# Placing a key tile's sums directly behind its weighted values in a four-layer network on one core

## What was changed

A step `sums` now has the same position as the step `values` of its key tile and follows it in the list, so TensorE issues the sixteen products one after the other. The positions of scores, maxima, denominators taken out of PSUM and the row products move a little, as do those of many steps of the other blocks. The lag of the DMA queue's steps becomes 7.4. Products, sizes, buffers and their number stay as they are.

```diff
--- before.py
+++ after.py
@@ -187,8 +187,8 @@
 
 
 
-KEY = dict(score=(-0.18, 0.01, 0.25, 0.39), values=(0.18,), sums=(0.55,), max=(0.73,),
-           take=(0.58, 1.04, 0.79, 1.66, 2.08), row=(-1.39, -1.01), ahead=(2,))
+KEY = dict(score=(-0.18, -0.05, 0.31, 0.39), values=(0.12,), max=(0.48,), take=(0.52, 1.16, 0.85, 1.72, 2.2),
+           row=(-1.57, -1.07), ahead=(2.25,))
 
 
 def attention():
@@ -197,7 +197,7 @@
     for kk in range(KT * BATCH):
         b, k = divmod(kk, KT)
         out += [(kk + KEY["score"][j], ("scores", b, k, j)) for j in range(G)]
-        out += [(kk + 1 + KEY[name][0], (name, b, k)) for name in ("values", "sums")]
+        out += [(kk + 1 + KEY["values"][0], (name, b, k)) for name in ("values", "sums")]
     ahead = NT + KEY["ahead"][0] - KEY["max"][0]
     out += [(n / G - ahead, ("max", *divmod(n, MAXIMA))) for n in range(MU, MAXIMA * BATCH)]
     for n in range(GCS * BATCH):
@@ -221,25 +221,25 @@
 
 
 
-AT = dict(gru0=(-46.95, -43.2), gru1=(-43, -39.25), norm0=(-41.4, -38.65), norm1=(-38.75, -37), next=(-39.3, -37.05),
-          route=(-37.35, -34.05), fetch=(-37.6, -33.8), scatter=(-34, -30.25), experts=(-29.9, -20),
+AT = dict(gru0=(-46.95, -43.2), gru1=(-43, -39.25), norm0=(-41.65, -38.9), norm1=(-38.75, -37), next=(-39.8, -37.05),
+          route=(-37.35, -36.05), fetch=(-38, -34.85), scatter=(-34, -30.25), experts=(-29.9, -20),
           gather=(-19.15, -16.35), second0=(-17.05, -15.65), second1=(-15.9, -14.35), qkv=(-15.85, -9.95),
-          heads=(-14.75, -7.35), ogate0=(0.85, 3.15), ogate1=(4.1, 6.9), third0=(30.25, 34.15),
-          third1=(34.35, 36.75), route2=(36.25, 38.75), scatter2=(37.15, 45), fetch2=(43.15, 46.05),
-          experts2=(44.85, 56.85), gather2=(58.4, 62.4), fourth0=(61.9, 66.75), fourth1=(65.85, 68))
-SECOND = dict(gru0=(-34.9, -30.65), gru1=(-29, -24.75), norm0=(-25.75, -20.6), norm1=(-20.45, -16.55),
-              next=(-8.45, -7.15), route=(-17.1, -16.6), fetch=(-3.8, -0.95), scatter=(-14.35, -14.1),
-              experts=(-3.2, 10.25), gather=(13.6, 14), second0=(15.15, 16.5), second1=(15.7, 18.65),
-              qkv=(16.2, 21.95), heads=(17.4, 24.5), ogate0=(33.1, 34.05), ogate1=(33.65, 35.7))
-FIRST = dict(banks=(-18.35, 3.85), fetch0=(-73.9, -66.95), fetch1=(-50.25, -46.4), row=(-3.95, -2.95),
-             gru0=(-70.6, -62.15), norm0=(-63.15, -58.1), route0=(-57.5, -51.7), dense0=(-54.75, -39.55),
-             second0=(-39.5, -36), qkv0=(-36.45, -34.15), heads0=(-35.1, -30.1), max0=(-28.15, -15.8),
-             gru1=(-47.85, -43.85), norm1=(-41.25, -39.35), route1=(-38.9, -37.2), dense1=(-38.9, -22.9),
-             second1=(-22.05, -20.35), qkv1=(-19.65, -13.35), heads1=(-14.15, -8.35), max1=(-9, -3.7),
-             next=(-43.2, -37.35), pack0=(-43.05, -16.5), pack1=(1.35, 13.65))
-LAST = dict(third0=(18.1, 20.6), route0=(26.8, 31.4), fetch0=(20.15, 27.45), dense0=(32.55, 35.65),
-            fourth0=(40.05, 43.75), third1=(33.2, 34.5), route1=(34.35, 35.75), fetch1=(33.6, 34.3),
-            dense1=(36.85, 37.9), fourth1=(44.85, 51.05))
+          heads=(-13.75, -6.25), ogate0=(0.85, 3.15), ogate1=(4.1, 6.9), third0=(30.75, 34.65),
+          third1=(34.35, 36.75), route2=(36.25, 38.75), scatter2=(38.5, 42.35), fetch2=(43.15, 46.15),
+          experts2=(44.85, 56.85), gather2=(59, 61.9), fourth0=(61.8, 66.75), fourth1=(65.95, 68.1))
+SECOND = dict(gru0=(-34.9, -30.65), gru1=(-29, -24.75), norm0=(-25.75, -20.85), norm1=(-20.45, -16.55),
+              next=(-6.7, -5.65), route=(-17.1, -16.6), fetch=(-4.15, -0.55), scatter=(-13.45, -10.1),
+              experts=(-3.2, 10.25), gather=(11.2, 13), second0=(15.15, 16.4), second1=(15.7, 18.8),
+              qkv=(16.2, 21.95), heads=(17.4, 24.5), ogate0=(32.6, 36.05), ogate1=(36.5, 37.05))
+FIRST = dict(banks=(-18.1, 4), fetch0=(-76.9, -72.05), fetch1=(-50.25, -47.9), row=(-3.95, -2.95),
+             gru0=(-70.8, -61.5), norm0=(-61.8, -59), route0=(-57.5, -52.7), dense0=(-54.75, -39.55),
+             second0=(-39.5, -36.75), qkv0=(-36.45, -34.65), heads0=(-35, -30), max0=(-28.15, -15.9),
+             gru1=(-47.85, -43.85), norm1=(-41.25, -39.35), route1=(-38.05, -36.45), dense1=(-38.9, -22.9),
+             second1=(-22.05, -20.35), qkv1=(-19.55, -13.25), heads1=(-14, -10.35), max1=(-9.55, -4.1),
+             next=(-41.7, -33.85), pack0=(-43.2, -15.15), pack1=(1.1, 13.15))
+LAST = dict(third0=(20.05, 22.95), route0=(27.7, 29.8), fetch0=(20.3, 29.7), dense0=(32.05, 35.65),
+            fourth0=(40, 44.7), third1=(33.1, 34.4), route1=(34.35, 35.75), fetch1=(34.2, 35.8),
+            dense1=(37.25, 37.3), fourth1=(40.75, 48.8))
 
 
 def spaced(units, window, at=0, count=1, of=0):
@@ -321,7 +321,7 @@
 
 
 MAIN = ("scores", "values", "sums", "max", "row", "place", "take_out")
-LATER = dict(act=0, vec=0, pool=0, sp=4.4)
+LATER = dict(act=0, vec=0, pool=0, sp=7.4)
 LAGS = dict(vec=dict(up=0, evac=0), act=dict(up=0, evac=0))
```

## The program it belongs to

```python
H, KV, D = (8, 2, 32)
B, S, _ = hidden_states.shape          # 4, 1024, 128
G = H // KV                            # 4 query heads share a key head
...
qg4 = q.reshape(B, KV, G, S, D)
scores = jnp.einsum('bkgsd,bktd->bkgst', qg4, k) / jnp.sqrt(jnp.asarray(D, q.dtype))
attn = jax.nn.softmax(scores, axis=-1)
out = jnp.einsum('bkgst,bktd->bkgsd', attn, v)
out = out.reshape(B, H, S, D).transpose(0, 2, 1, 3).reshape(B, S, H * D)
out = out * jax.nn.silu(gate)
return out @ Wo
```

## Baseline

| what | before |
|---|---|
| median of 3 runs | 1197.09 us (1191.77 to 1198.0) |
| profiled execution, its own time | 1188.79 us |
| profiled span | 1186.9 us |
| TensorE busy | 1067.2 us (90%) |
| VectorE busy | 806.6 us (68%) |
| ScalarE busy | 617.6 us (52%) |
| GpSimd busy | 268.6 us (23%) |
| mean granted TensorE clock | 0.951 |
| share of TensorE in the chain that ended last | 60% |

### Its profile

The page is one execution under the profiler, slowest core; times in us unless marked ns, Lnnn a source line. Parts: engine busy times, 40 slices in busy tenths (PEclk is TensorE's granted clock), DMA queues, the critical chain, the costliest instruction groups (busy, mean ns, idle before and its releaser), DMA issues.

```text
span 1186.9 us, 18412 instructions
## 1 busy us (share of the span) xinstructions
PE 1067.2 (90%) x6234; PEld 617.6 (52%) x6234; DVE 806.6 (68%) x2081; ACT 617.6 (52%) x1316; POOL 268.6 (23%) x266
## 2 busy tenths in 40 slices
PE   2989956999999989998999889998999988999997
PEld 1555644766345446664565346664564433565475
DVE  4587875667788875675867886775657877564563
ACT  1346533454477544455766445445775544656543
POOL 2333315000500050315000650414004105001300
PEclk8899975999899999999999899999999999999999
DMA  4123202654100032554331233554331002344121
GB/s 123 40 65 117 88 18 71 205 164 141 41 1 1 18 116 69 155 160 144 93 93 49 61 118 89 170 156 135 85 104 45 17 9 81 111 132 134 46 78 30
DMA packets 96212, 106.07 MB, mean 89 GB/s; under 512 B 12400, under 2 KB 74744, under 8 KB 96120
## 3 DMA queue, kind: packets, MB, share of 16 engines
q1 hardware_dynamic: 89464, 92.18, 26.6%
q0 software_dynamic: 6144, 12.60, 3.6%
q10 hardware_dynamic: 512, 0.13, 0.1%
HBM read 84.29 MB, written 26.22 MB: 93 GB/s over the span
## 4 chain that ended last, share of the span: by engine, by line
PE 60%; DVE 16%; issue 9%; POOL 8%; ACT 4%; DMA 3%; SPq 0%; ACTq 0%; DVEq 0%; POOLq 0%
PE ps L771 7%; PE ps L718 7%; PE ps L800 6%; PE ps L663 6%; PE ps L811 6%; PE ps L787 6%; POOL y L1455 5%; PE ps L729 5%; PE ps L673 4%; DVE mpart L1345 4%; PE ps L755 3%; POOL xs_rows L1437 2%; DVE rden L1374 2%; ACT xt L879 2%; PE ps L738 1%
## 5 line engine op out<-in xcount | busy, mean ns | idle before, releaser
L1345 DVE TENSOR_REDUCE mpart<-ps 128x1 f32<-128x512 f32 x512 | 343.5, 685 | 148.2 <-PE ps L771 145.9
L999 ACT ACTIVATE prob<-ps 128x512 f32<-128x512 f32 x512 | 290.0, 596 | 203.9 <-PE ps L787 201.2
L771 PE MATMUL ps<-kT,qT 96*128 96x512 f32 x512 | 247.1, 487 | 17.2 <-DVE mpart L1345 16.6
L787 PE MATMUL ps<-qT,kT 97*128 97x512 f32 x512 | 203.4, 426 | 1.5 <-ACT prob L999 1.5
L771 PEld LDWEIGHTS ps<-kT,qT 96*128 96x128 f32 x512 | 100.0, 196 | 162.9 <-DVE mpart L1345 117.5
L1455 POOL DMA_INDIRECT y<-ys_rows,slot x96 | 91.8, 956 | 295.4 <-DMA ys_rows<-ys 160.0
L811 PE MATMUL ps<-prob,twos 128*32 128x512 f32 x1024 | 141.2, 624 | 0.0
L800 PE MATMUL ps<-prob,val 128*32 128x512 f32 x1024 | 139.8, 619 | 0.0
L1437 POOL DMA_INDIRECT xs_rows<-xt,slot x96 | 93.6, 975 | 187.7 <-DVE slot L1256 137.2
L718 PEld LDWEIGHTS ps<-xsT,w 128*128 128x128 f32 x828 | 109.0, 196 | 28.3 <-issue 22.8
L718 PE MATMUL ps<-xsT,w 128*128 128x128 f32 x828 | 114.8, 283 | 1.5 <-issue 0.7
(11 more groups left out here) (183 smaller groups left out, 1322.3 us busy)
## 6 DMA issues: line engine op xcount, KB each, us to landing
w<-packed SPq DMA_DIRECT2D x69, 384.0 KB, 3.7
w<-packed SPq DMA_DIRECT2D x69, 321.0 KB, 3.5
xs<-xs_rows SPq DMA_DIRECT2D x30, 256.0 KB, 4.5
ys_rows<-ys SPq DMA_DIRECT2D x30, 256.0 KB, 4.5
x_seq<-in_xT SPq DMA_DIRECT2D x4, 512.0 KB, 4.3
w<-in_up SPq DMA_DIRECT2D x16, 128.0 KB, 2.3
w<-in_gate_up SPq DMA_DIRECT2D x16, 128.0 KB, 2.4
w<-in_down SPq DMA_DIRECT2D x16, 128.0 KB, 2.7
```

The source lines that it names most:

```text
L771: pe.matmul(ps[:, to], qT[0:3 * HD, (b * GCS + m // MU) % NQS, j, t % TPC * P:(t % TPC + 1) * P], kT[0:3 * HD, b % 2, g, chunk(c)], start= ...
L787: pe.matmul(ps[:, to], kT[:, b % 2, group_and_chunk(gc)[0], t * P:(t + 1) * P], qT[:, (b * GCS + gc) % NQS, j], start=True, stop=True).the ...
L999: act.activation(prob[n % NP][:, j], ps[:, bank["score", n * G + j]], ACT.Exp, scale=SCALE)\
L1345: vec.tensor_reduce(mpart[:, g, j, t, c:c + 1], ps[:, bank["max", b, m]], AX.X, ALU.max)\
```

## Expected

TensorE was taken to bound the stretch from 330 us on. Saving 0.30 us in each of 127 key tiles gives 38 us; three quarters, 28 us, off the kernel before (1197.09 us) gives 1169 us, range 1155 to 1186 us.

## Timing with the edit

Change in run time: +1.6%.

| kernel | median | of runs | against the kernel before, with 95% interval |
|---|---|---|---|
| before | 1197.09 us | 1191.77 to 1198.0 | |
| changed | 1213.31 us | 1208.35 to 1218.35 | 1.0155 (1.0105 to 1.0205) |

The profiled execution of the changed kernel took 1218.35 us, with a span of 1216.4 us and a mean granted clock of 0.932; the other two had spans of 1206.4 and 1211.4 us at clocks of 0.95 and 0.934. So the kernel loses about 20 us even where its mean clock is near the 0.951 of before. The profiled execution of the kernel before was 8 us quicker than its median and that of the changed kernel 5 us slower, so the traces differ by 29.5 us and the medians by 16 us.

A forecast was written before the change was run, and what follows sets the result against it.

The forecast's parts named there:

- one such boundary: Per key tile on TensorE: sums directly behind values cut 3.32 us to 3.02 us, 0.30 us less.
- do not shrink: TensorE's idle 66 of 936 us, among others for row maxima and row products, would not shrink with a quicker TensorE.
- three quarters: Share of the saved TensorE time counted as reaching the end: 28 us, with nothing for stages before 250 us.
- 38 us forecast: TensorE time saved in the attention: 0.30 us per key tile over 127 key tiles.
- the moved steps: No cost was counted for them; the DMA queue's larger lag was said to change no order.
- the forecast gain: Whole kernel: 28 us less, to 1169 us; faster by over 0.5% with a chance of 0.88.
- The rival that was named: VectorE runs dry about 0.5 us per key tile during sixteen products, giving 1222 us; chance of slower 0.06.
- VectorE's busy share: From 330 us on, 58 to 74%, given with VectorE's other work in between as speaking against the slower outcome.

## Looking back

### Why the prediction was wrong

**What held.** The prediction priced a boundary between the products of full width and the groups of eight narrow ones, and took one such boundary away per key tile by putting the sums directly behind the values (the merge). In the key tiles near the end, where scores are nearly alone, the distances came out as priced: sums start 0.88 us after values, and the next product 0.98 us later.

**The step that failed.** It was said that TensorE's waits "do not shrink", and by that they were taken as fixed, so that three quarters of the 38 us forecast would reach the end. They did not stay, they grew by as much as the merge saved. The changed kernel and the same kernel with only the merge undone were both profiled at a mean clock of 0.932. TensorE is busy for 1070.8 instead of 1088.1 us and idle for 145.6 instead of 127.3 us: 17 us gained, 18 us lost. With only the merge made on the old positions, idle time grew by 40 us (119.7 to 159.8 us) and the kernel took 42 us more.

**A size that was off, and a term left out.** The saving was worked out for a key tile in which scores stand nearly alone and multiplied by 127. An estimate from the two traces on the new positions sets each distance between the starts of two products at full clock against a short one of its kind (the tenth percentile over all traces of this case). By it the work itself became shorter by about 26 us, not 38 us. And the prediction gave the moved steps no cost: without the merge they made the kernel 2.1% slower (1216.62 us, 1.0208, interval 1.0136 to 1.0281), about 25 us.

**The main cause: the merge gained nothing, because new waits of TensorE took what it saved.** On the old positions it costs 42 us, on the new ones nothing that can be measured, so that there the 25 us of the new positions are what is left. Nowhere did the forecast gain appear:

| pair, without and with the merge | the merge costs | TensorE idle, profiled executions | mean clock of all executions |
|---|---|---|---|
| old positions | 42 us | 119.7 to 159.8 us | 0.943 to 0.933 |
| new positions | nothing measurable | 127.3 to 145.6 us | 0.934 to 0.939 |
| old, reductions for the maxima halved | 28 us | 112.7 to 142.8 us | 0.948 to 0.938 |
| old, reductions and exponentials halved | 26 us | 110.2 to 137.1 us | 0.953 to 0.937 |
| old, third bank for the maxima | 18 us | 122.3 to 156.8 us | 0.936 to 0.932 |

**Where the waits come from: rings of two banks.** Scores and maxima have two PSUM banks each. A third product has to wait for the turn of the first bank: its product, the exponential or reduction that reads it, and two handovers. In the last key tiles this turn measures 1.18 to 1.19 us, of which the exponential is 0.6 us. With values and sums apart there is a group of about 1 us after every two scores, the pairs start 1.66 us apart, and the turn is covered: 3.32 us per key tile, no wait. With both together the banks stand ready during most of the 1.86 us of narrow products, and then four scores come in one go: 0.88 + 0.98 + 1.18 + 0.92 us = 3.96 us per key tile. The boundary gave back 0.30 us, and 0.94 us of waits came in its place. The traces show this plainly only in those key tiles, four in the changed kernel, which lose under 3 us in all. For the others it is inferred. By the estimate from distances, products waited longer ahead of maxima and scores by about 17 us with the merge on the new positions and 19 us on the old ones. With halved reductions this was 8 us, with both halved 9 us, with a third bank for the maxima 9 us. So a quicker consumer and one more bank both help, and by about the same. That the number of banks matters more than the speed of the consumers is not shown: the third bank brought the wait ahead of maxima from 24.2 to 5.3 us, but that the merge then cost only 18 us comes in part from the kernel it is measured against, which itself ran at a lower clock (0.936). On the old positions these ring waits are also only part of the 40 us of added idle time. The rest lies ahead of row products and, in small pieces, ahead of steps of the other blocks.

**A second part: a dependent step lost its cover.** On the old positions, the sums stood between a chunk's last maximum and the row product that needs the maximum's reduction. With the merge nothing of that size stands there: with the merge alone TensorE waited ahead of 14 row products for 26.4 us, instead of ahead of 8 for 14.8 us. This part is 9.5 to 11.6 us in all four pairs on the old positions, whatever was halved or added. On the new ones it is absent: 18.4 us with the merge, 20.8 us without.

**The clock.** The granted clock is 0.94 in both stretches from 330 to 950 us, where it was 0.98 and 0.97. An example of a fall and of what stood ahead of it: in the changed kernel, from 397 to 407 us TensorE was busy for 7.3 of 10 us at full clock, and then had 6.8 us at 1.2 GHz, busy throughout:

```profile
397.00:407.00 10.00, 7.30 (x46) 3.48 (x39) 9.06 (x25) 5.19 (x11) 1.01 (x1) 1.00 0.17 54
407.00:413.80 6.80, 6.80 (x28) 3.07 (x27) 4.11 (x14) 1.92 (x5) 0.00 (x0) 0.50 0.00 0
```

A wait may so be paid for a second time, but how far is open. The Trainium skill, page "TensorE: Matmul & The Clock Gate", section "HAM oscillation — how this bites in real kernels", prices time at the lower clock as that time x (1 - 1.2/2.4). By it, as an estimate, the 55 us more at 1.2 GHz (103 instead of 48 us from the first key tile's values on) would cost 27 us at most. Executions of the kernel before alone agree with the order of size: among 19 on one chip, three with a mean clock of 0.932 took 1200 to 1203 us, and two with 0.949 and 0.950 took 1185 and 1187 us, so 0.01 of mean clock goes with about 9 us. By that, as an estimate, 14 of the 26 us in the pair with both halved, 9 of the 42 us with the merge alone and 3 of the 18 us with the third bank go with the clock. The skill's section "A second HAM failure mode: psum-queue depth-cycling" tells of short idle times between groups of products, made by cycling through PSUM banks, that make the clock swing. The traces agree with it in part: with the merge alone idle time rose by 40 us and time at 1.2 GHz behind the first key tile's values from 48 to 89 us, but with the new positions alone idle time rose by only 8 us and that time rose to 83 us as well. No run here held the clock fixed, so it stays open whether a merged run lowers it by itself, whatever waits there are.

**The new positions.** They bring TensorE 20.9 us more busy time and 7.6 us more idle time without the merge, so their cost is mostly not waiting. On them the merge costs nothing that can be measured, where it costs 42 us on the old ones. So they take up the merge's waits in part, at a price of their own: changed kernel 1.0155, merge alone 1.0351. Which of the moved steps cost is open. The attention's new positions without those of the other blocks deadlock and have no time. With the merge alone, 1233.84 us, the sign of the result is clear without them.

**The rival that was named.** It said that sixteen products hold TensorE for 1.9 us, that VectorE with its two banks of maxima runs dry for 0.5 us per key tile, and that this gives 1222 us. The direction was right, and the chance of 0.06 far too low. That 1213.31 us lies near its number is luck: it counts on about 64 us of VectorE running dry, and VectorE's idle time ahead of these reductions rose from 148.2 to 156.8 us in the changed kernel. Its mechanism was in part right: halved reductions took 14 us off the 42 us, but 28 us stayed. VectorE's busy share, which was held against the rival, says little on such waits: ScalarE was busy for only 2.27 of the 3.96 us of a last key tile, and TensorE still had to wait for it there.

### What to carry to other kernels

Before two groups of products are put together to save a boundary, count for each ring of PSUM banks how many products fall into the time between the groups, and how often the ring then has to turn. A turn is the product, its consumer and the handovers (here 1.19 us with a consumer of 0.6 us). A group that stands between two pairs is cover, and can be worth more than its boundary: in the key tiles where scores stood nearly alone 0.30 us was saved and 0.94 us lost. Look also for steps whose input is made under the group that moves, and do not read safety from the busy share of the consumer. Measure moved positions apart from the merge that they were moved for.

### What the runs showed of the hardware

- A group of eight products of 128 x 32 weights and 512 columns takes 0.99 to 1.00 us ahead of a product of full width, but 0.88 us ahead of another such group. Behind a group, the first product of full width is followed by the next after 0.34 us instead of 0.23 us, and 0.33 us pass from the last one to the next group. A boundary costs about 0.3 us in all, on both sides together.
- Halving the columns of an exponential (0.60 us for one of 512; two of 256 take 0.66 us) shortened a bank's turn only from 1.19 to 0.97 us.
- The same products in another order had twice the time at 1.2 GHz: 103 us in the changed kernel from the first key tile's values on, 48 us before, in kernels in which TensorE was busy for 88 and 90% of the span.
- Executions of one and the same kernel differed in mean granted clock from 0.932 to 0.950, and in time from 1203 to 1185 us.
